# Eleven whole tables by products, 60 gathers, the last 128 samples as two halves

### What does this kernel compute?

```python
e = jnp.stack([tbl_0[ids[:, 0]], ..., tbl_25[ids[:, 25]]], axis=1)      # 512 x 26 x 128
combined = jnp.concatenate([dense_features[:, None, :], e], axis=1)     # 512 x 27 x 128
interactions = jnp.einsum('bnd,bmd->bnm', combined, combined)
flat = interactions[:, _TRIU_I, _TRIU_J]                                # 351 pairs
h = jnp.concatenate([dense_features, flat, dense_features], axis=1)     # 512 x 607
h = jnp.maximum(h @ W_top1 + b_top1, 0.0)                               # 512 wide
h = jnp.maximum(h @ W_top2 + b_top2, 0.0)                               # 256 wide
y = h @ W_top3
```

### Which lines change?

Ten tables of 1000 rows and one of 1250 are read whole for all samples; the long one, in ten chunks, is multiplied in two halves of 256 samples, the second after the first tile's dot products. The other 15 tables are one concatenated array, from which 45 gathers serve the first three tiles. For the last 128 samples, units A and B of 64 samples each take seven gathers whose upper 64 lanes read one table and whose lower 64 lanes another (their ids and offsets are added on VectorE), and one plain gather serves both. Dot products, pair transposes and the first two layers run for A and B one after the other. Dense features and weights are loaded between the tables; before, they came after all tables, two of them after the first dot products.

```diff
-SHORT = min(ROWS)
-WHOLE, PARTIAL_FROM = 9, 2
-ONE_HOT = [f for f in range(TABLES) if ROWS[f] == SHORT][:WHOLE + 1]
-CHUNKS = SHORT // ROW_PARTS
+ONE_HOT = [f for f in range(TABLES) if ROWS[f] == SHORT] + [ROWS.index(LONG)]
+CHUNKS = [ROWS[f] // ROW_PARTS for f in ONE_HOT]
...
+PLAIN = [(t, k) for t in range(SPLIT_TILE) for k in range(NG)] + [(SPLIT_TILE, NG - 1)]
+MIXED_COLUMNS = [(h, i) for h in range(2) for i in range(MIXED)]
...
+GATHER_LOTS = [[list(range(k, min(k + 4, NG))) for k in range(0, NG, 4)] for _ in range(SPLIT_TILE)]
+GATHER_LOTS += [[[0, 1, 2, 3], [4, 5, 6, None]], [[0, 1, 2, 3], [4, 5], [6]]]
...
-WARM_PRODUCTS, WARM_AFTER_IDS = 7, 5
-RAW_RING, SPLIT_RING, ONE_HOT_RING, SPREAD_RING = 3, 2, 2, 2
+WARM_PRODUCTS, WARM_AFTER_IDS = 5, 4
+RAW_RING, SPLIT_RING, SPREAD_RING = 3, 2, 2
...
+    early = {1: (0, 0), 2: (0, 1), 3: (0, 2), 4: (0, 3), 5: (1, 0), 7: (1, 1), 8: (1, 2), 9: (1, 3)}
     order = []
...
+    for q in range(LAST):
+        order.append(("one_hot", q, None))
+        if q in early:
+            order += lots(*early[q])
+
+    order += [("one_hot", LAST, 0), ("gram", 0, 0), ("gram", 0, 1), ("one_hot", LAST, 1), *lots(2, 0), ("turn", 0)]
+
+    order += [("gram", 1, 0), *layer1(0, 0, 1), ("gram", 1, 1), *layer1(0, 2, 3),
+              *lots(2, 1, 2), ("turn", 1), *layer2(0), *lots(2, 3)]
+
+    order += [("gram", 2, 0), *layer1(1, 0, 1), ("layer3", 0), ("gram", 2, 1), *layer1(1, 2, 3),
+              *lots(UNIT_A, 0), ("turn", 2), *layer2(1), *lots(UNIT_A, 1)]
+
+    order += [("gram", UNIT_A, 0), *layer1(2, 0, 1), ("layer3", 1), *layer1(2, 2, 3), *lots(UNIT_B, 0),
+              ("turn", UNIT_A), *layer2(2), *lots(UNIT_B, 1, 2)]
+
+    order += [("gram", UNIT_B, 0), *[("dense", UNIT_B, m) for m in range(FILL_BANKS)],
+              *layer1(UNIT_A, 0, 1), ("layer3", 2), *layer1(UNIT_A, 2, 3), ("turn", UNIT_B), *layer2(UNIT_A),
+              *layer1(UNIT_B, 0, 1, 2, 3), ("layer2_both", UNIT_B), ("layer3", SPLIT_TILE)]
...
             load_table(0)
             load_table(1)
             sp.dma_start(consts[:], small).then_inc(consts_in, 16)
-            for q in range(2, NQ):
+            load_table(2)
+            load_table(3)
+            sp.dma_start(dense[:], dense_t).then_inc(dense_in, 16)
+            load_table(4)
+            sp.dma_start(w_dense_parts[:], w_dense).then_inc(w_dense_in, 16)
+            load_table(5)
+            sp.dma_start(w_pairs_sb[:], w_pairs).then_inc(w_pairs_in, 16)
+            load_table(6)
+            load_table(7)
+            sp.dma_start(w2_sb[:], w2).then_inc(w2_in, 16)
+            for q in range(8, NQ):
                 load_table(q)

-            sp.dma_start(dense[:], dense_t).then_inc(dense_in, 16)
-            sp.dma_start(w_dense_parts[:], w_dense).then_inc(w_dense_in, 16)
-            sp.wait_ge(gram_done, 1)
-            sp.dma_start(w_pairs_sb[:], w_pairs).then_inc(w_pairs_in, 16)
-            sp.dma_start(w2_sb[:], w2).then_inc(w2_in, 16)
...
+            for u in range(UNITS):
+                if u == UNIT_A:
+                    pool.wait_ge(mixed_ids_ready, 1)
+                for lot, members in enumerate(GATHER_LOTS[u]):
                     for k in members:
+                        at = gather_column(u, k)
+                        mixed = at >= len(PLAIN)
+                        rows = (mixed_ids[:, at - len(PLAIN):at - len(PLAIN) + 1] if mixed else
+                                gather_ids[:, at:at + 1])
                         pool.indirect_dma_start(
+                            out=gathered[:, at, :], out_offset=None, in_=gathered_tables,
+                            in_offset=bass.IndirectOffsetOnAxis(ap=rows, axis=0),
+                            element_offset=0 if mixed else GATHERED_AT[PLAIN[at][1]] * D,
+                        ).then_inc(rows_in[u][lot], 16)
...
+            dve.wait_ge(gather_ids_in, 16)
+            nc.vector.tensor_tensor(mixed_ids[:], gather_ids[:, len(PLAIN):ID_COLUMNS], gather_ids[:, ID_COLUMNS:],
+                                    ALU.add).then_inc(mixed_ids_ready, 1)
...
-            def multiply_table(k, q):
+            def multiply_table(k, q, half):
                 bank_free(k)
+                n = columns_of(half)
+                sums = fill_bank[k % FILL_BANKS][:, 0:n.stop - n.start]
```

More of the change, by code:

```diff
@@ L43 @@
 HALF_BLOCKS1 = UNIT_BLOCKS1 // 2
-SHORT = min(ROWS)
-WHOLE, PARTIAL_FROM = 9, 2
-ONE_HOT = [f for f in range(TABLES) if ROWS[f] == SHORT][:WHOLE + 1]
-PARTIAL = ONE_HOT[WHOLE]
-GATHERED = [PARTIAL] + [f for f in range(TABLES) if f not in ONE_HOT]
 ROW_PARTS = 125
-CHUNKS = SHORT // ROW_PARTS
+SHORT, LONG = min(ROWS), sorted(set(ROWS))[1]
+ONE_HOT = [f for f in range(TABLES) if ROWS[f] == SHORT] + [ROWS.index(LONG)]
+GATHERED = [f for f in range(TABLES) if f not in ONE_HOT]
 NQ, NG = len(ONE_HOT), len(GATHERED)
+LAST = NQ - 1
+GATHERED_AT = [sum(ROWS[f] for f in GATHERED[:k]) for k in range(NG)]
+CHUNKS = [ROWS[f] // ROW_PARTS for f in ONE_HOT]
+RAW_AT, RAW_CHUNKS = [0, 8, 18], 26
+SPLIT_AT, SPLIT_CHUNKS = [0, 10], 18
 TILE = P
 TILES = BATCH // TILE
+SPLIT_TILE = TILES - 1
+HALF_TILE = TILE // 2
+UNITS = TILES + 1
+UNIT_A, UNIT_B = TILES - 1, TILES
 SLOTS = FEATURES
-FEATURE_OF_SLOT = [0] + [f + 1 for f in ONE_HOT[:WHOLE]] + [f + 1 for f in GATHERED]
+FEATURE_OF_SLOT = [0] + [f + 1 for f in ONE_HOT] + [f + 1 for f in GATHERED]
 SAMPLES_AT_ONCE = 4
@@ L102, in stages @@
 def stages():
[L109 to L115, removed]
-    order = []
[L118 to L125, removed]
@@ L136, in stages, with lots, layer1, layer2 @@
-    order += [("gram", 3, 0), ("gram", 3, 1), ("layer2", 2, 0), ("layer2", 2, 1), ("dense", 3, 0),
-              ("turn", 3), ("dense", 3, 1), ("dense", 3, 2), ("layer3", 1),
-              *layer1(3, 0, 1, 2, 3), ("layer2_both", 3), ("layer3", 2), ("layer3", 3)]
+    def lots(u, *numbers):
+        return [("gather", u, lot) for lot in numbers]
+    def layer1(u, *blocks):
+        return [("layer1", u, m) for m in blocks]
+    def layer2(u):
+        return [("layer2", u, 0), ("layer2", u, 1)]
@@ L143, with samples_of, lanes_of, width_of @@
 FILLS = [s for s in STAGES if s[0] in ("one_hot", "gather")]
-def first_sample(q):
-    return 0 if q < WHOLE else PARTIAL_FROM * TILE
+def samples_of(u):
+    if u < SPLIT_TILE:
+        return slice(u * TILE, (u + 1) * TILE)
+    return slice(SPLIT_TILE * TILE + (u - UNIT_A) * HALF_TILE, SPLIT_TILE * TILE + (u - UNIT_A + 1) * HALF_TILE)
+def lanes_of(u):
+    if u < SPLIT_TILE:
+        return slice(0, TILE)
+    return slice((u - UNIT_A) * HALF_TILE, (u - UNIT_A + 1) * HALF_TILE)
+def width_of(u):
+    return TILE if u < SPLIT_TILE else HALF_TILE
+def columns_of(half):
+    return slice(0, BATCH) if half is None else slice(half * BATCH // 2, (half + 1) * BATCH // 2)
 def fills_with(q):
-    return FILLS.index(("one_hot", q)) + 1
+    return max(k for k, s in enumerate(FILLS) if s[:2] == ("one_hot", q)) + 1
+def grams_until(u):
+    return sum(s[0] == "gram" and s[1] <= u for s in STAGES)
 def copier(k):
@@ L171, in before_in_bank, with last_fill_of, dlrm_tower @@
     return k - FILL_BANKS if k >= FILL_BANKS else None
[L174 to L179, removed]
+def last_fill_of(u):
+    first = samples_of(u).start
+    return max(k for k, s in enumerate(FILLS)
+               if s[0] == "gather" and s[1] == u or s[0] == "one_hot" and columns_of(s[2]).start <= first
+               or s == ("gather", UNIT_A, 1) and u == UNIT_B)
+def dlrm_tower(nc, ids_gather, ids_one_hot, spread, dense_t, tables, gathered_tables, w_pairs, w_dense, w2, small,
+               out):
     f32, f32r, f16, i32 = mybir.dt.float32, mybir.dt.float32r, mybir.dt.float16, mybir.dt.int32
@@ L264, in dlrm_tower @@
         table_in = [sem(f"table_in{r}") for r in range(RAW_RING)]
-        rows_in = [[sem(f"rows_in{t}_{lot}") for lot in range(len(GATHER_LOTS[t]))] for t in range(TILES)]
+        rows_in = [[sem(f"rows_in{u}_{lot}") for lot in range(len(GATHER_LOTS[u]))] for u in range(UNITS)]
         w_pairs_in = sem("w_pairs_in")
@@ new lines, in _, with fill_copies @@
+                            in_offset=bass.IndirectOffsetOnAxis(ap=rows, axis=0),
+                            element_offset=0 if mixed else GATHERED_AT[PLAIN[at][1]] * D,
+                        ).then_inc(rows_in[u][lot], 16)
+        def fill_copies(k):
+            kind, u, lot = FILLS[k]
+            b = fill_bank[k % FILL_BANKS]
+            if kind == "one_hot":
+                n = columns_of(lot)
+                return [(columns[:, n, 1 + u], b[:, 0:n.stop - n.start])]
+            members = [m for m in GATHER_LOTS[u][lot] if m is not None]
+            alone = len(members) < len(GATHER_LOTS[u][lot])
+            features = len(members) * (1 if u < SPLIT_TILE else 2)
+            slot = 1 + NQ + members[0] * features // len(members)
+            width = width_of(u)
+            done = [(columns[:, samples_of(u), slot:slot + features],
```

(116 more changed lines are left out.)

208 lines of the change are left out of this document (102 added, 106 removed).

### Where does the old version spend its time?

The page is one execution under the profiler, slowest core; times in us unless marked ns, Lnnn a source line. Parts: engine busy times, 40 slices in busy tenths (PEclk is TensorE's granted clock), DMA queues, the critical chain, the costliest instruction groups (busy, mean ns, idle before and its releaser), DMA issues.

```text
span 111.3 us, 3390 instructions
## 1 busy us (share of the span) xinstructions
PE 95.7 (86%) x1492; PEld 77.7 (70%) x1492; DVE 53.9 (48%) x145; ACT 43.0 (39%) x69; POOL 70.1 (63%) x70
## 2 busy tenths in 40 slices
PE   5999999999999999950959059999999999929992
PEld 2138687787876878830859058989888998829992
DVE  0198979978979789790007000017304432207020
ACT  5255449476494773980201014223101422003310
POOL 1777787777778777777777777767777772000000
PEclk9999999999999999999656955899999999999999
DMA  1998868546364941111249722221221221000000
GB/s 31 269 261 194 244 189 230 162 118 219 66 209 121 312 171 37 44 44 50 71 107 277 229 63 66 53 53 47 59 63 55 47 53 47 6 0 6 0 0 1
DMA packets 4714, 11.90 MB, mean 107 GB/s; under 512 B 1734, under 2 KB 1862, under 8 KB 4700
## 3 DMA queue, kind: packets, MB, share of 16 engines
q1 hardware_dynamic: 2588, 7.36, 22.8%
q0 software_dynamic: 2112, 4.33, 15.1%
HBM read 11.69 MB, written 0.00 MB: 105 GB/s over the span
## 4 chain that ended last, share of the span: by engine, by line
POOL 61%; issue 20%; PE 11%; DMA 4%; POOLq 1%; ACT 0%
POOL gathered L336 61%; DMA gathered<-tbl,gather_ids 2%; PE gram_banks L550 2%; PE fill_bank L584 2%; PE layer_bank L599 2%; PE gram_banks L599 2%; DMA gather_ids<-ids_gather 2%; PE layer_bank L584 1%; PE layer_bank L610 1%; POOLq L184 1%; PE fill_bank L575 1%; PE layer_bank L575 0%; PE pairs_bank L562 0%; PE fill_bank L532 0%; ACT y L419 0%
## 5 line engine op out<-in xcount | busy, mean ns | idle before, releaser
L336 POOL DMA_INDIRECT gathered<-tbl,gather_ids x66 | 69.9, 1059 | 22.1 <-issue 19.8
L393 ACT COPY columns<-fill_bank 128x512 f32<-128x512 f32 (+2 forms) x26 | 21.3, 827 | 41.4 <-PE fill_bank L532 21.3
L519 PE MATMUL fill_bank<-one_hot,table_hi 125*128 125x512 f32 (+1 forms) x80 | 31.5, 410 | 4.0 <-issue 4.0
L519 PE MATMUL fill_bank<-one_hot,table_lo 125*128 125x512 f32 (+1 forms) x80 | 29.9, 390 | 0.0
L435 DVE TENSOR_SCALAR one_hot<-shifted_ids 125x512 fp32r<-125x512 f32 (+1 forms) x80 | 27.9, 419 | 2.2 <-ACT shifted_ids L368 2.2
L519 PEld LDWEIGHTS fill_bank<-one_hot,table_lo 125*128 125x128 f32 x80 | 15.8, 197 | 6.9 <-issue 4.1
L466 DVE STREAM_TRANSPOSE gram<-gram_banks 128x864 f32<-128x864 f32 x4 | 4.3, 1084 | 32.2 <-PE gram_banks L550 32.2
L519 PEld LDWEIGHTS fill_bank<-one_hot,table_hi 125*128 125x128 f32 x80 | 16.1, 203 | 4.8 <-issue 2.0
L550 PE MATMUL gram_banks<-columns 128*27 128x27 f32 x1024 | 13.9, 205 | 4.1 <-issue 3.7
L550 PEld LDWEIGHTS gram_banks<-columns 128*27 128x27 f32 x1024 | 12.1, 116 | 6.2 <-issue 5.1
L532 PE MATMUL fill_bank<-consts,gathered 128*128 128x128 f32 x66 | 11.5, 294 | 4.3 <-DMA gathered<-tbl,gather_ids 4.3
(11 more groups left out here) (38 smaller groups left out, 51.1 us busy)
## 6 DMA issues: line engine op xcount, KB each, us to landing
table_raw<-tbl SPq DMA_DIRECT2D x10, 448.0 KB
gathered<-tbl,gather_ids POOLq DMA_INDIRECT x66, 3.4
w_pairs_sb<-w_pairs SPq DMA_DIRECT2D x1, 756.0 KB
table_raw<-tbl SPq DMA_DIRECT2D x10, 52.0 KB
w_dense_parts<-w_dense SPq DMA_DIRECT2D x1, 512.0 KB, 5.3
w_sb<-w SPq DMA_DIRECT2D x1, 512.0 KB, 7.6
dense<-dense_t SPq DMA_DIRECT2D x1, 256.0 KB, 4.1
consts<-small SPq DMA_DIRECT2D x1, 68.0 KB, 5.6
```

Of the source, the lines that this page charges most:

```text
L336: pool.indirect_dma_start(out=gathered[:, t, k, :], out_offset=None, in_=tables[GATHERED[k]], in_offset=bass.IndirectOffsetOnAxis(ap=gathe ...
L393: copy(*fill_copy(k)).then_inc(copied["act"], 1)
L519: last = nc.tensor.matmul(fill_bank[k % FILL_BANKS][:, 0:BATCH - first], part[0:ROW_PARTS, q % SPLIT_RING, c, :], one_hot[0:ROW_PARTS, q % ...
```

### What were the times without the change?

| | us |
|---|---|
| median of 3 runs (lowest, highest) | 112.61 (111.9, 112.79) |
| profiled execution: time, span | 113.39, 111.3 |

### What was predicted before the run?

With fewer gathers, TensorE and VectorE were to take over from GpSimd as the bound. A span of 106.5 us, about 2 us for a timed run and 0.8 us of profiled excess over the median gave 108.0 us, range 105.0 to 111.0.

### Faster or slower?

The kernel now needs 9.2% more time.

| | before | after |
|---|---|---|
| median of 4 runs, us (lowest, highest) | 112.7 (111.9, 114.45) | 126.72 (122.44, 130.85) |
| profiled execution: time, span, us | 113.39, 111.3 | 122.44, 120.6 |

The kernel became slower: ratio 1.092, with a 95% interval of 1.079 to 1.105.

A forecast was written before the change was run, and what follows sets the result against it.

The forecast's parts named there:

- a span of 106.5 us plus 2 less 0.8: Whole kernel: forecast span, plus about 2 us for a timed run, less the profiled run's 0.8 us over the median.
- The gathers no longer set the end: GpSimd's gathers: six fewer at 1.23 us each end them 7.4 us earlier, near 86.5 us; TensorE and VectorE take over.
- TensorE and VectorE fill the tables' stage, and the first dot products start at 56 us: Table stage: tables fill the 4.03 us wait and go past it, so first dot products start at 56, not 53.35 us.
- The last half's dot products start at 93 us: Last 64 samples: TensorE's pieces added up put their dot products' start at 93 us, 2 us ahead of before.
- Half of the last layers done meanwhile saves 1 us: Closing work: half of the last layers is done before the end, saving perhaps another 1 us.
- less 1.8 and 1 us: Closing work: 1.8 us saved by dot products of only 64 samples, perhaps 1 us by half the last layers done meanwhile.
- Full clock throughout gives 2.7 us back: TensorE from the first dot products: full clock returns some 2.7 us of 11.84 us of work at 0.77.
- The weights, loaded between the tables, could delay them and make the kernel slower: Table loading: 2.04 MB of weights compete with tables; wholly exposed, 9 us more, 117 us; chance of slower overall 0.07.

### Why was the prediction wrong?

The forecast was 108.0 us, between 105.0 and 111.0, and so faster than the 112.7 us of the kernel before; the kernel takes 122.4 to 123.2 us. (The forecast's own terms, a span of 106.5 us plus 2 less 0.8, make 107.7 us; the difference doesn't matter here.)

The main cause of the slowdown is that TensorE, which sets the end after the change, got 13.0 us more work (busy 95.7 us before, 108.7 us after), of which only 3.7 us came back as less waiting (15.6 and 11.9 us idle). The extra work is the tables' (39.4 to 47.5 us busy) and that of the first two layers (27.7 to 35.6 us), which run twice over the last 128 samples. The runs show both: with these layers run once for all 128 samples the span fell from 120.6 to 115.3 us, and with the long table gathered again, and so ten tables whole, to 111.6 us in the profiled run (113.39 us; its other three took 115.7 to 120.9 us). The order of TensorE's work had a share as well: with the gather transposes alone moved earlier the span was 113.6 us.

Point by point:

- **The gathers no longer set the end: right.** They were forecast to end 7.4 us earlier, near 86.5 us. GpSimd's last gather ends at 86.5 us, 5.9 us earlier than before (92.4 us), and TensorE transposes its rows only at 102.9 us. With six gathers put back into the kernel after the span was 119.7 us, with four more in place of the long table 111.6 us. So in this kernel the six gathers fewer buy nothing: TensorE comes later than they do.
- **TensorE and VectorE fill the tables' stage, and the first dot products start at 56 us: nearly right.** They start at 57.68 us (before: 53.35 us), with 0.84 us of waiting for the copy of the long table's first half.
- **The last half's dot products start at 93 us: wrong by 10.9 us, the largest failing step.** The pieces were added at the pace of a stretch of the kernel before that ran undisturbed. From the first dot products on they were to take 37 us and took 46.2 us. The dot products were put at 1.8 us a half tile (64 samples) and 12.6 us in all; they took 17.2 us with the stops inside them (1.00, 1.39, 0.30 and 1.69 us). The kernel before had such stops too, of 1.30 and 2.45 us in its dot products, and most of TensorE's idle time in the 16 us after 60 us was one, 4.04 us in its tenth table; the forecast counted it among the waits for gathers. No wait was counted for the copies ahead of them, and three such waits cost 3.0 us (from the start of a lot's last transpose to the first dot product: 0.97, 1.28 and 0.77 us, of which TensorE was idle 0.70, 1.01 and 0.49 us). The layers at half clock took 1.3 us more. With only the lots of transposes moved ahead of where the dot products need them, this stretch took 39.5 us and the span was 113.6 us, 7.0 us less: the step had taken for granted that a TensorE without gathers to wait for has nothing to wait for.
- **Half of the last layers done meanwhile saves 1 us: wrong in sign.** Six instructions of a layer (three products, two instructions each) take 0.67 us at 64 columns and at 128, so two halves cost two wholes. Running these layers once took 5.3 us off the span. From the last dot products on, the forecast had 13.5 us; the kernel takes 16.7 us. With the layers run once it was 13.3 us, with the third tile's second layer (1.8 us) moved into it, so 11.5 us like for like. The forecast had taken this stretch from the kernel before, less 1.8 and 1 us: there it was 16.0 us, with a stop of 2.45 us and that second layer in it, and the kernel after, with neither there, still takes longer. The Trainium skill, "TensorE: Matmul & The Clock Gate", section "LDWEIGHTS (loading the stationary operand)", says that a weight load's time goes by the columns of the stationary block, about 107 ns for 128 by its formula, an estimate. The traces agree at 128 columns, with 0.11 us an instruction at either moving width, and not at the 27 columns of the dot products, where the formula gives 22.5 ns, an estimate too, and an instruction with its own weight load took some 14 ns. No run here varied the weights alone, so that they set the layers' pace is not shown.
- **Full clock throughout gives 2.7 us back: mostly right.** The long stretch at 0.77 is gone; 3.4 us at half clock came back with a wait of 1.69 us.
- **The weights, loaded between the tables, could delay them and make the kernel slower: not seen.** With the old loading order the span was 120.0 us. The kernel did come out slower, but not by this way.

The two failing steps together: with the layers run once and the lots of transposes moved ahead the span was 109.0 us, beside the 106.5 us of the forecast. Its median of 113.02 us (110.92 to 113.76) is no clear gain on the kernel before's 113.46 us there (111.97 to 115.2). So even without these two, the work moved to TensorE uses up about what its shorter waits give back.

Open is what the stops inside the dot products are; no run changed the instruction supply alone, but the traces point to it. In the kernel after the stops come behind the 239th dot-product instruction of the first tile, the 82nd of the second tile and, 0.30 us long, the 66th of its second half. Counting each with its weight load and all between, that is 252 and 256 instructions apart; and the page's instruction queue moved 12 packets, of 16 KB each in the trace. The trace has one of them from 60.11 to 61.18 us, 1.36 us before the products resume at 62.54 us. It is so each time: in the traces of all eight kernels TensorE stops 24 times for 0.17 us or more in the middle of dot products or of a table's products, and each stop ends 1.27 to 1.53 us after the end of such a packet, the 4.04 us of the kernel before too (packet from 62.85 to 63.92 us, products again at 65.28 us). The Trainium skill, "Runtime: NRT & Kernel Launch", section "Instruction fetch mechanics", gives blocks of 256 instructions and says that crossing one is mostly hidden; the blocks agree with this count, the hiding does not, with 1.00, 1.39 and 1.69 us. With the lots moved ahead, which takes no instructions away, the stop of 1.39 us is gone: the packet came from 63.85 to 64.78 us, before the second tile's dot products start at 65.30 us, where in the kernel after it came from 66.02 to 67.38 us, with those products begun at 66.13 us. Why it came earlier is not shown. The kernel before had such stops too (3.7 us on the dot products), so they don't by themselves explain the difference.

### What carries over to other kernels?

Before work is moved off the engine that ends the chain, add up the busy time of the engine that receives it, against its idle time in the same stretch: here 13.0 us of work came in and only 3.7 us of waits went. Cutting a tile's moving columns in half halves nothing where the time is the same at both widths, so read the cost of the narrow form from the trace, or from a form near it, before splitting. When the wait that used to give slack goes, every copy that stood in its shadow becomes a wait of its own, and the order of the stages has to be set again.

### What did the runs show of the hardware?

- Layer products in float32, a weight load of 128 columns before each, ran at the same pace with 64 moving columns as with 128: 0.67 us for six instructions (three products).
- A run of 256 dot-product instructions (27 columns each, a weight load before each) went at some 14 ns an instruction (128 in 1.80 us in the kernel before) with stops of 0.3 to 2.5 us in the middle of a run, for which the profile names no other engine and no transfer of data. Each ended 1.27 to 1.53 us after a 16 KB packet on the instruction queue did, in all eight traces; that the packet is the cause was not tried.
- A stop of 1.69 us inside the dot products came with 3.4 us at a granted clock of 1.2 GHz. The length of the stop alone doesn't decide it: one of 1.36 us (six gathers more) came with such a stretch too, and stops of 1.57 and 1.59 us (layers run once; weights loaded late) with none.
- DMA engines 0.99 busy at 276 GB/s, against 0.83 at 223 GB/s, left the tables' products in step: TensorE was busy for 15.83 and 16.00 of 16 us.
